# Routed tail of a four-stage network on one core: three groups of batches made four, GpSimd's indirect DMAs paced by PE's counts, deeper buffers

**Trace summary.** One profiled execution on the slowest core, in us unless ns is written; L12 is line 12 of the kernel. 1 busy time (PEld: TensorE's weight loads), 2 busy tenths in 40 slices (PEclk: granted clock), 3 DMA queues, 4 the chain that ended last, 5 costly groups with the idle time before them and its releaser, 6 DMA issues. The chain is left out here.

```text
span 2925.4 us, 63228 instructions
## 1 busy us (share of the span) xinstructions
PE 2438.0 (83%) x24662; PEld 1406.2 (48%) x24666; DVE 1571.2 (54%) x2607; ACT 1795.6 (61%) x2682; POOL 733.6 (25%) x1006
## 2 busy tenths in 40 slices
PE   6888887986689799839999999999999787198970
PEld 3555554554577566523333333333333376176750
DVE  5767668576775577536555445555445277031023
ACT  3444535353555345439999999999999633066430
POOL 2203030110000067621111121211121114735155
PEclk9999999997899899869999999999999897599985
DMA  7800000002000034556676756676755144378675
GB/s 254 276 15 1 1 1 1 1 1 46 1 1 1 1 109 143 146 111 110 124 121 120 116 101 106 133 119 118 120 100 102 37 148 159 115 243 268 235 263 157
DMA packets 251996, 308.83 MB, mean 106 GB/s; under 512 B 100544, under 2 KB 180160, under 8 KB 251584
## 3 DMA queue, kind: packets, MB, share of 16 engines
q1 hardware_dynamic: 237344, 269.49, 39.0%
q0 software_dynamic: 12288, 33.57, 3.5%
q10 hardware_dynamic: 2080, 1.84, 0.2%
HBM read 157.23 MB, written 147.59 MB: 104 GB/s over the span
## 5 line engine op out<-in xcount | busy, mean ns | idle before, releaser
L1790 ACT ACTIVATE at_PT<-at_pS 128x1024 f32<-128x1024 f32 (+2 forms) x1152 | 1002.1, 1242 | 9.2 <-PE at_pS L1817 9.1
L1648 POOL TENSOR_SCALAR_AFFINE_SELECT at_PT<-at_PT 128x256 f32<-128x256 f32 (+1 forms) x384 | 195.4, 518 | 822.3 <-ACT at_PT L1790 821.9
L1817 PE MATMUL at_pS<-hd_QT,hd_KT 99*32 99x512 bf16 (+3 forms) x5120 | 318.6, 351 | 6.4 <-DVE at_QT L1762 4.9
L1817 PE MATMUL at_pS<-at_QT,at_KT 99*32 99x512 bf16 (+3 forms) x5120 | 315.4, 348 | 3.1 <-issue 1.5
L1738 DVE COPY at_OT<-at_pO 128x512 f32<-128x512 f32 x64 | 44.3, 691 | 474.4 <-PE at_pO L1835 469.8
L1835 PE MATMUL at_pO<-at_PT,at_V 128*32 128x512 f32 (+3 forms) x2560 | 288.8, 529 | 2.4 <-issue 2.1
L1835 PE MATMUL at_pO<-at_PT,hd_V 128*32 128x512 f32 (+3 forms) x2560 | 289.2, 529 | 0.2 <-issue 0.2
L2361 PE MATMUL tl_bank<-tl_W,tl_xT 128*128 x896 | 229.1, 396 | 15.7 <-issue 12.0
L1817 PEld LDWEIGHTS at_pS<-hd_QT,hd_KT 99*32 99x32 bf16 x5120 | 113.4, 95 | 263.3 <-ACT at_PT L1790 169.7
L1817 PEld LDWEIGHTS at_pS<-at_QT,at_KT 99*32 99x32 bf16 x5120 | 113.1, 95 | 258.1 <-ACT at_PT L1790 166.7
L451 ACT ACTIVATE la_ft<-la_ft 128x1024 f32<-128x1024 f32 x128 | 135.2, 1056 | 161.8 <-DVE la_ft L274 161.7
(11 more groups left out here) (352 smaller groups left out, 4153.3 us busy)
## 6 DMA issues: line engine op xcount, KB each, us to landing
tl_xin<-rows_in SPq DMA_DIRECT2D x56, 512.0 KB
rows_out<-tl_yout SPq DMA_DIRECT2D x56, 512.0 KB
score_terms<-at_parts SPq DMA_DIRECT2D x60, 384.0 KB, 5.7
rows_in<-la_zeros SPq DMA_DIRECT2D x8, 2048.0 KB, 7.6
rotated_qk<-qk_qkT SPq DMA_DIRECT2D x16, 1024.0 KB, 4.3
at_qk<-rotated_qk SPq DMA_DIRECT2D x60, 256.0 KB, 4.3
rows_in<-la_zeros SPq DMA_DIRECT2D x4, 3072.0 KB, 11.4
values<-qk_rv SPq DMA_DIRECT2D x64, 192.0 KB, 4.6
```

The source lines that it names most:

```text
L1648: nc.gpsimd.affine_select(out=d, in_=d, compare_op=ALU.is_ge, fill=0.0, base=0, pattern=of, channel_multiplier=-1).then_inc(masked, 1)
L1790: nc.scalar.activation(PT[u % 6][:, 0:banks, 0:width], pS[u % 3][:, 0:banks, 0:width], ACT.Exp, scale=HD ** -0.5).then_inc(exp_done, 1)
L1817: last = mm(pS[u % 3][r:r + 32, b, col:col + 512 - off], KT[par][0:KS, h, kb * P + r:kb * P + r + 32], QT[par][0:KS, h, c * 512 + off:(c + ...
```

**Timings so far.**

| | us |
|---|---|
| median of three runs | 2928.7 (2928.48 to 2937.42) |
| the profiled execution | 2927.18 |
| its span | 2925.4 |
| PE busy | 2438.0 |
| ACT busy | 1795.6 |
| DVE busy | 1571.2 |
| POOL busy | 733.6 |

**Computes.**

```
x = x + attn_out @ Wo.T                      # end of the third stage, done in the tail too
xn = layernorm(x)
rw = softmax(xn @ router_w.T)                # 32 experts
vals, idx = top_k(rw, 2)
w_masked = zeros.at[row, idx].set(vals)
out = sum over e of (xn * w_masked[:, e]) @ expert_weights[e]
x = x + out
```

**Patch.** The groups become one batch each: four groups of 64 blocks, 256 blocks and 128 pairs in all. `rows_in` and `rows_out` grow by 32 blocks each. With one batch to a group, the counts need no carry from batch to batch, the ranks of batch 1 need not be kept (`kept` and `keep_rank` go), `offsets` runs for each batch, and DVE does `offsets(b)` and `places(b)` at the seventh add of the next batch. POOL's scatters of tile i of a group wait for a count of projected pairs (group 0) or of multiplied pairs (groups 1 to 3), and so do its gathers for groups 0 to 2; the gathers for the last group wait for no count. `sent` has eight counters in place of two (NO = 8), and the gathers four slots in place of two (NS_ = 4).

```
-TAIL = ((0, TPB), (TPB, 2 * TPB), (3 * TPB, TPB))
+TAIL = tuple((b * TPB, TPB) for b in range(B))
-    NB, NX, NY, NS_, NO = 4, 4, 2, 2, 2
+    NB, NX, NY, NS_, NO = 4, 4, 2, 4, 8
...
+            def scatter_beside(g, i):
+                if g == 0:
+                    pool.wait_ge(projected, 17 + i * 3 // 4)
+                else:
+                    pairs = {1: i - 4, 2: 12 + i, 3: 28 + i}[g]
+                    if pairs > 0:
+                        pool.wait_ge(multiplied, pairs)
+
+            def gather_beside(g, i):
+                if g < len(TAIL) - 1:
+                    pool.wait_ge(multiplied, {0: 44 + i, 1: 66 + 3 * i // 2, 2: 97 + i}[g])
...
                     if t >= NO:
                         pool.wait_ge(sent[t % NO], 32 * (t // NO))
+                    scatter_beside(g, t - t0)
...
                     if t >= NS_:
                         pool.wait_ge(added, t - NS_ + 1)
+                    gather_beside(g, t - t0)
...
-                if b * TPB != TAIL[batch_group[b]][0]:
-                    v.tensor_tensor(A(Inc[u]), A(Inc[u]), per(Inc[1 - u][:, TPB - 1, :]), ALU.add)
-                    dve.drain()
...
-                if p == 14:
-                    offsets(0)
-                    places(0)
-                if p == 17:
-                    name(0)
-                    weights(0)
-                if p == 22:
-                    keep_rank(1)
-                if p == 23:
-                    weights(1)
-                if p == 30:
-                    offsets(1)
-                    places(1)
-            places(2)
+                if b >= 0 and x == 6:
+                    offsets(b)
+                    places(b)
+                if p in (17, 25):
+                    name(p // 8 - 2)
+                    weights(p // 8 - 2)
...
-                if 36 <= j < 60:
-                    restore(16 + 2 * (j - 36))
-                    restore(16 + 2 * (j - 36) + 1)
+                if 40 <= j < 56:
+                    restore(16 + 2 * (j - 40))
+                    restore(16 + 2 * (j - 40) + 1)
+                if 72 <= j < 80:
+                    restore(48 + 2 * (j - 72))
+                    restore(48 + 2 * (j - 72) + 1)
```

More of the change, by code:

```diff
@@ L1875, in tail @@
     group_of = [g for g, n in enumerate(BLOCKS) for _ in range(n)]
-    batch_group = [next(g for g, (t0, tiles) in enumerate(TAIL) if t0 <= b * TPB < t0 + tiles) for b in range(B)]
-    last_batch = [(t0 + tiles) // TPB - 1 for t0, tiles in TAIL]
     NQ = ALL // NB
@@ L1902, in tail @@
     nb, sa, sb_ = (mem.sb(n, [P, E1]) for n in ("nb", "sa", "sb"))
-    kept = mem.sb("kept", [P, TPB, E1])
     off, low, wcol = mem.sb("off", [P, E1]), mem.sb("low", [P, E1]), mem.sb("wcol", [P, 1])
@@ L2103, in weights @@
                 dve.drain()
-            def keep_rank(b):
-                dve.wait_ge(ranked, b + 1)
-                v.tensor_copy(A(kept), pRk[:, :].rearrange("p (t e) -> p t e", e=E1)).then_inc(rank_taken, 1)
             def offsets(g):
-                dve.wait_ge(ranked, last_batch[g] + 1)
+                dve.wait_ge(ranked, g + 1)
                 v.tensor_scalar(nbi[:, :], pC[:, 0:E1], float(P - 1), None, ALU.add)
@@ L2133, in places @@
                 u = b % 2
[L2134 to L2137, removed]
+                v.tensor_tensor(A(t1), pRk[:, :].rearrange("p (t e) -> p t e", e=E1), per(off[:, :]), ALU.add).then_inc(rank_taken, 1)
                 dve.drain()
@@ L2185, in _ @@
                         less(b)
-                if p == 14:
-                    offsets(0)
-                    places(0)
-                if p == 17:
-                    name(0)
-                    weights(0)
-                if p == 22:
-                    keep_rank(1)
-                if p == 23:
-                    weights(1)
-                if p == 30:
-                    offsets(1)
-                    places(1)
-            places(2)
+                if b >= 0 and x == 6:
[4 more added lines that the diff above has]
+                    weights(p // 8 - 2)
             norms(3)
             scaled(3)
-            name(1)
+            name(2)
             first(3)
@@ L2206, in _ @@
             less(3)
-            offsets(2)
+            offsets(3)
             places(3)
-            name(2)
+            name(3)
             weights(2)
@@ L2329, in rank @@
                     pe.wait_ge(rank_taken, b)
-                if b == last_batch[batch_group[b]]:
-                    mm(pC[:, 0:E1], onesb[:, :], Inc[b % 2][:, TPB - 1, :], start=True, stop=True)
+                mm(pC[:, 0:E1], onesb[:, :], Inc[b % 2][:, TPB - 1, :], start=True, stop=True)
                 mm(pRk[:, :], notb[:, :], Mb[b % 2][:, :, :].rearrange("p t e -> p (t e)"), start=True, stop=False)
@@ L2378, in _ @@
                     logits(n - 2)
[L2379 to L2387, removed]
+                if n in (13, 21, 29):
+                    rank(n // 8 - 1)
+                if n in (16, 24, 32):
+                    turn_which(n // 8 - 2)
             pe.wait_ge(w_loaded, 2 * DC * 8 * 16)
@@ L2397, in _ @@
                 if j == 16:
-                    turn_which(2)
+                    turn_which(3)
 def build(nc, io):
```

**Outcome.** New time over old: 0.9917, so faster.

The changed kernel takes 2904.7 us (median of 5 runs, 2900.3 to 2909.4) where the kernel before takes 2928.5 (5 runs, 2923.7 to 2937.4): a ratio of 0.9917, 95% interval 0.9896 to 0.9939. So it is 24 us faster, where the forecast was 40. The profiled execution took 2907.42 us.

The account below looks back on a forecast made before the run. Taken as bound by PE signals held back by POOL's unbroken DMA run; start 2488.4, products 343.0 and return 54 give span 2885.4, 2887.2 with 1.8 around it, and 1.5 more to the median: forecast 2889 us, range 2855 to 2922.

Parts of the forecast that it names:

- What bounds the kernel: Early products: a long unbroken run of POOL's indirect DMAs holds back PE's signals, leaving PE idle 65.2 us.
- The third rival: Start of the products: the stall has another cause and stays, giving 2952 us, slower; chance 0.08.
- twelve gathers: Near the last products: gathers from 2819.82 to 2832.20 with few pauses, POOL's share over 0.9, then PE waits 2.96 us.
- DVE in the projection: Projection loop: a third offsets and places at add 22 costs 6 us, so the first product starts at 2488.4.
- Group 1's burst: Start of the products: the burst goes; 43 scatter tiles beside pairs add 10.8 us in place of the 72.7 us stall.
- The sign that the prediction had named: Before 2565: PE's idle stretches of 13 to 28 us gone, no ACT wait for a late signal over 5 us.
- the lag of the pacing: Pairs beside scatters and gathers: POOL, nearly as slow as PE, runs almost without pause; 10 us, the middle of 0 to 21.
- the upper end: Pacing beside products: signals on time only up to some 0.85 POOL share, 2.98 us a tile, about 21 us in all.
- 0.5 for each of 48 tiles: Pairs 44 to 112: gathers of groups 0 to 2 beside products add 24 us.
- Return: After the last product: 32 gathers of the last group and the end take 54 us in place of 85.8.
- The stall of 72.7 us: Product part of the kernel before: measured 357.2 us against 284.5 worked out from pair and tile costs.
- Clean pacing: Products: POOL and PE interleave without lag, gathers at 0.41 us a tile, giving 2875 us; chance 0.22.

Follow-up runs that it names:

- e3: The kernel before with three waited-for fills on POOL (some 3 us) after every fourth tile of group 1's scatter: 2909.7 us, ratio 0.9902.
- e1: The changed kernel without its waits for counts; four groups and deep buffers kept: 3066.5 us, ratio 1.0434.
- e11: The changed kernel without any count, with two scatter tiles and two gather slots (the four groups alone): 2932.8 us, ratio 1.0005.
- e8: The kernel before with group 1's scatters writing 64 of each row's 256 columns, that part of the result left out: 2931.1 us, ratio 1.0.
- e5: The changed kernel with two sent counters in place of eight, four gather slots kept: 2904.8 us, ratio 0.9912.
- e2: The changed kernel with two sent counters and two gather slots as before, counts kept: 2898.9 us, ratio 0.989.
- e4: The changed kernel with counts of groups 1 to 3 and the first gathers five pairs later, no group 1 tile scattered in the projection: 2905.0 us, ratio 0.9884.
- e7: The changed kernel with two sent counters, four gather slots and counts spread evenly, six pairs for five tiles: 2894.1 us, ratio 0.988.
- e9: e7 with four gather tiles ahead only in the last group, two in the groups before: 2879.4 us, ratio 0.982.
- e10: The changed kernel with its own counts, two sent counters, and four gather tiles ahead only in the last group: 2874.3 us, ratio 0.9809.
- e6: The changed kernel with eight sent counters kept and two gather slots in place of four: 2908.0 us, ratio 0.9924.
- e12: e10 with counts only on the scatters of groups 1 to 3, none on group 0's scatters or any gather: 2878.9 us, ratio 0.9817.

**Why the prediction was right, and where it was off.**

**What bounds the kernel: right.** The stall was read as PE's signals held back by an unbroken run of POOL's DMAs, from a coincidence alone. Pauses alone remove it (e3), taking the counts away brings it back (e1, e11), and bytes do not matter (e8). The third rival, another cause, falls: PE's idle time goes where POOL's run goes, into the end of the projection (e11) or to the first gathers (e5). Two readings of rows were off. PE's idle time begins at 2504.38 - 13.63 = 2490.75, 16 us into POOL's run; what is late from about 10 us on is its signal. And the "twelve gathers" before PE's last wait are ten, so POOL's share there is 10 x 1.25 of 13.3, 0.94, and not 12 x 1.25, which is more than 13.3.

That the signals are late, and whose, can be read off the trace of before. One PE row, and ACT's rows in the same stretch:

```profile
2489.64 1.10 PE L2361 MATMUL tl_bank<-tl_W,tl_xT 128*128 x4 [1.62 <-issue]
```

```profile
2493.88 0.60 ACT L2237 ACTIVATE tl_yout<-tl_bank 128x512 f32<-128x512 f32 x1 [10.79 <-remote]
2503.73 0.60 ACT L2230 ACTIVATE tl_xT<-tl_bank 128x512 f32<-128x512 f32 x1 [9.26 <-remote]
...
2536.63 0.60 ACT L2230 ACTIVATE tl_xT<-tl_bank 128x512 f32<-128x512 f32 x1 [9.90 <-remote]
...
2558.33 0.60 ACT L2237 ACTIVATE tl_yout<-tl_bank 128x512 f32<-128x512 f32 x1 [21.10 <-remote]
```

The third pair's product ends at 2490.74, and ACT copies it at 2558.33, 67.6 us later. In the other direction nothing is late: the copy of 2536.63 ends at 2537.23, and PE goes on at 2537.37. ACT's copies also come as if PE's instructions were told of one by one and slowly. From 2503.73 to 2526.13 are 22.4 us, and what PE had done between the two signals were 8 weight loads and 8 matmuls, 1.40 us each; the other three intervals give 1.2 to 1.4. In e5's four transposes, a load and a matmul in 2.80 us each, PE goes at the same pace. This fits the rows; the way behind it is not shown.

The Trainium skill's rule (SBUF — State Buffer, Who interferes with whom: "PE and ACT never wait on anyone.") may hold for the ports that it speaks of, but read as a forecast it does not agree with these runs: in 2500 to 2550 of e11, and of the kernel before, DVE did nothing at all, so no port pair was contended, and yet PE and ACT stood still while POOL issued. By what way POOL's issues slow PE and its signals, no run shows.

**DVE in the projection: right in kind, put too high, and the hit at 2488.4 is in part luck.** The first product starts at 2488.34 in e2 and at 2491 to 2493 in e4, e5, e7, e9 and e10. But the start moves before the change in the tail can act. The first work of step 15, at 2397.12 before, is at 2401.95 in the changed kernel, and at 2403.76 and 2400.06 in e3 and e8, which run the same instructions up to there as the kernel before. From that row to the first product are 85.3 us before, 86.9 in e3 and 86.1 in e8, against 88.6 to 90.3 in e2, e4, e5, e7, e9 and e10: some 3.5 us where 6 had been put.

**The step that failed: "Group 1's burst. It goes: five of its tiles are free of a count".** Those five tiles were counted as free of cost. With the last four of group 0 they make 18 issues without a pause in the projection, where PE, ACT and DVE feed each other with little slack. The first product came 13.1 us late, 4.8 of it ahead of step 15 (2401.95 for 2397.12). From step 15 on the changed kernel takes 99.6 us, 14.3 more than before; e4 gets 9.2 of them back, e2 and e10 10.7 and 11.0. The sign that the prediction had named, no wait of ACT over 5 us for a late signal, failed there too, with 14.98. What had been read off the products, that signals are late from about 10 us into a run, had to be held against every run that the change makes, not only against the one that it removes.

**The mis-sized term: the lag of the pacing,** 10 us, "the middle". Measured, the products took 352.2 us against 333.0 without any lag, so the lag was 19.2, near the upper end of 21. Nearly all of it lies beside scatters: 2.96 us a pair up to quad 21, against 2.98 worked out for the upper end, and 9.7 us for the quad from 21 to 22, where the last scatters and the first gathers make one run. Beside gathers the measured 2.63 a pair is what 2.33 and 0.5 for each of 48 tiles give over 84 pairs, 2.62. The term hangs on the depth: eight tiles let POOL issue 8 to 12 scatters in a row, two break it up at the landings, and the 19.7 us between 352.2 and 332.5 (e10) are about the whole of it, 8.6 of them up to quad 21 and the rest behind, where e10 has two gather slots for four. The prediction gave the depth of eight no term of its own; that was the part of the change that cost.

**Return: right.** 51.9 for 54. The first gather starts 4.1 us behind the last product (4.3), and 32 take 41.8 us with their last gap (40.1). Four slots against two are 52 to 63 us (e2, e6), 11 us.

**Where the gain went.** The stall of 72.7 us was removed. 37 us of it pay for 16 more pairs; the return gives back 85.8 - 51.9 = 33.9; the start takes 2501.5 - 2482.4 = 19.1, 4.8 of them ahead of step 15; and 352.2 - (357.2 - 72.7 + 37.3) = 30.4 go into the scatters and gathers that now lie beside products, their lag with them. "Clean pacing" at 2875, the rival with no lag, is what the kernel becomes once the scatters are two tiles deep and only the last group's gathers four: 2874.3 (e10), 2879.4 (e9) and 2878.9 (e12), all some 1.8% under the kernel before.

**Open:** why e4's products lose what its start gained; why e2's runs spread by 30 us; how a signal is delayed, and whether it is the issue or its 128 rows that does it. Every time here is of an execution whose span and clock were traced, so no run tells whether tracing has a part in the stall.

**What to carry to other kernels.**

Where one engine issues a long row of indirect DMAs beside others that hand each other work, look for idle stretches ended by signals that should long have come, and break the row up: here a wait for a landing or for the other side's count every two to six issues was enough, and the tiles left free of a count need the same look as the rest. The deeper ring did not help a stream that kept up anyway; it only took the pauses out, and depth paid just where nothing else ran, for the last gathers. A regrouping and a pacing that come in one change are worth separating: here the first alone was worth nothing (e11), and the gain came with the second (e2). The pacing without the regrouping was run only as e3's pauses, 26 us.

**What the runs showed of the hardware.**

An indirect DMA of 128 rows occupies POOL for 0.96 us (median) and the next begins 0.30 later, with 1 KB rows and with 256-byte rows alike (e8). Beside unbroken runs of 18 and 52 issues ACT waited 14.98 and 39.14 us for signals (the changed kernel, e11). With scatters eight tiles deep the pairs of quads 0 to 21 took 2.96 to 3.06 us (the changed kernel, e6, e4), with scatters two deep 2.55 to 2.76 (e2, e5, e7, e9, e10, e12), and a pair takes 2.33 without any (before, quads 29 to 40). A pause of 3 us after every 8 issues was enough, and POOL may be busy with fills in it (e3); a shorter one was not tried. In the stall PE's signals to ACT were late, by up to 67.6 us, and ACT's to PE were not (before); they came at 1.2 to 1.4 us for each instruction that PE had done, and in e5 PE issued four transposes at that pace. The stall costs clock too: PE was granted 0.50 to 0.57 in the stalled windows (before, e8, e11) and 0.97 to 1.00 in the changed kernel's.
